# A six-layer decoder kernel: an earlier query copy, tiles side by side in the last stage, tile 0 first at the expert block's ends

## The chip, the cores and the metric

The kernel runs on all 8 cores of one Trainium2 chip. Each core takes 4 of the 32 batches and works alone; nothing passes between cores. The metric is the device time in microseconds (us) of the slowest core. Five engines run their own instruction streams in order: TensorE (PE; its weight loads are PEld), VectorE (DVE), ScalarE (ACT), GpSimd (POOL) and SyncE (SP), which here only issues transfers. They meet at semaphores.

## The reference

Six sublayers follow one another on x (32 batches, 64 positions, 128 features); each ends in `x = layernorm(x + sublayer(x))`, without scale or shift:

- A: linear attention with features elu+1.
- B: attention with 16 heads over the second input (the context), causal mask, with biases.
- C: 6 feed-forward experts of width 512 with relu: 2 shared ones, whose mean is added, and 4 routed ones, weighted by a softmax gate of which the two largest weights are kept.
- D: causal self-attention with 16 heads and rotary embedding.
- E: attention with queries from x over the context, a table of relative biases and a key mask.
- F: the last of 8 experts alone (width 512, gelu), times its softmax probability: `y = (h @ W2 + b2) * probs[:, 7:8]`.

## The kernel before, in words

A core's 256 tokens are two tiles of 128 (t = 0 and 1); a batch is 64 rows, so a tile holds two. Everything is float32, and a float32 matrix product of 128 columns runs as two passes of TensorE. All weights are loaded at the start by SyncE's queue in the order of use. The order of the work is written out by hand, engine by engine; there is no planner.

The normalizations are numbered n = 0 to 5 (after A to F). VectorE takes statistics (`collect`, L929) and their mean and variance (`variance`, L933), and `normalize` (L958) writes x_new. The factor 1/sqrt(variance + eps) comes on one of two ways, called `deviation` in both streams: on ScalarE as Ln and Exp (L714, L719), or on GpSimd as a power (L1193), for which VectorE first adds eps (L937). Before, n = 1, 2, 3 and tile 1 of n = 5 go by ScalarE and the others by GpSimd. TensorE then turns x_new (`turn_x`, L361), ScalarE copies the turned tile into `xT` (`take_xT`, L724), and the next sublayer's products read that.

**Expert block C.** `first_tile` (L581) runs the first expert's four hidden blocks for tile 0 with their outputs while tile 1 is still being normalized; `feed_forward` (L590) runs them for tile 1, then both gates (`gate`, L530), then the other experts' blocks on both tiles at once. ScalarE applies relu and bias (`activate`, L777). VectorE adds each expert's output, weighted, to y_C (`add_sum_C`, L1102), then takes both tiles' statistics (`both_statistics`, L939) and normalizes both.

**Attention D.** `open_rotated` (L396) puts the biases of keys and queries, plain and turned, into PSUM; `project_rotated` (L378) adds the projections. VectorE multiplies by cosine and sine (`rope_products`, L979) and adds (`rope_sum`, L987), in the order: keys of tile 0, then the products of tile 0's queries and of tile 1's keys and queries, then the sums, of which tile 0's queries come first. ScalarE and GpSimd spread the keys over heads (L737, L1235). TensorE's order is masks of tile 0, `project_values` (L387) of both tiles, scores of tile 0, masks and scores of tile 1.

**The body of an attention** (`attention_body`, one on each engine): row maximum of a tile (L994), subtraction (L1008), exponential on ScalarE (L745), turning on TensorE (L433), copies, products with the values (L460), division (L922, L924), output projection (L471). At the end of D's body TensorE projects E's queries (`project`, L373) and computes E's scores (L419) tile by tile; ScalarE copies the projected queries out of PSUM (`take_q`, L726). Tile 1's copy stands in E's body, behind the first exponential:

```
                exponentiate(lay, 0, 0)
                if lay is LAYER_E:
                    take_q(LAYER_E, 1)
                exponentiate(lay, 0, 1)
```

**Last stage F.** `first_tile(1)` and `feed_forward(1)` compute the one expert. `router_shift` (L1070) and `router_weight` (L1078) make the softmax weight on VectorE; GpSimd computes its exponentials as a power of e (L1210), ahead of the deviation of (5, 0) in its stream. The bias is weighted and added to x on VectorE (L1089), then the expert's output (L1131). VectorE finishes tile 0 with its normalization before it begins tile 1's weight. SyncE and ScalarE each store one tile.

`keep_busy` (its product is L304) issues products of a column of zeros that nobody reads.

## Time and profile before

| | |
|---|---|
| runs, median (lowest to highest) | 95.57 us of 3 (95.54 to 96.92) |
| the profiled execution | 94.96 us |
| its span on the slowest core (core 2) | 93.0 us; the cores lie from 92.0 to 93.0 |
| mean granted TensorE clock of the cores | 0.976 to 0.994 of full speed |
| busy on core 2 | PE 80.1 us, DVE 51.6, ACT 48.2, POOL 22.6 |
| transfers | 6.73 MB, nearly all in the first 28 us |

The span runs from the first to the last instruction of a core; the profiled execution's time is 1.96 us longer. PE's busy time counts products that overlap and the fillers of `keep_busy`, so it is no measure of need. What sets the time is read from the chain of waits and, stage by stage, from the timeline. All rows below are of core 2.

### The profile page before, as it was taken

The numbers are of one execution on the slowest core, as the hardware profiler recorded it, in microseconds if no ns is written. First come the engines' busy times: TensorE is split into PE (matmuls) and PEld (weight loads), VectorE is DVE, ScalarE is ACT, GpSimd is POOL, SyncE is SP. The second block draws the span as 40 slices with busy tenths as digits, with TensorE's granted clock in tenths as the row PEclk, the third lists the DMA queues.
The fourth block names the chain that finished last, engine by engine and source line by source line (L and its number), as shares of the span: only waits on it lengthen the run. The fifth ranks groups of instructions, "written<-read, shape, count | busy, mean of one in ns | idle before, by whom it ended". The sixth has DMA issues, their size and how long they took to land.

```text
span 93.0 us, 1862 instructions; the slowest of 8 cores (92.0 to 93.0 us)
## 1 busy us (share of the span) xinstructions
PE 80.1 (86%) x691; PEld 58.7 (63%) x691; DVE 51.6 (56%) x162; ACT 48.2 (52%) x126; POOL 22.6 (24%) x30
## 2 busy tenths in 40 slices
PE   6998997999998999999999999899893999998300
PEld 2694553368676899999999683288521578667200
DVE  0206897997721159420224485988659487445660
ACT  4024087297264575645541658688553498255620
POOL 7411065000007920000000047970000001066500
PEclk9999999999999999999999999999999999999955
DMA  2699999999960000000000000000000000000000
GB/s 58 134 242 292 253 276 309 328 315 275 171 163 0 0 0 4 0 0 0 7 0 0 0 0 0 0 7 0 0 0 0 0 7 0 0 0 0 0 28 28
DMA packets 3049, 6.73 MB, mean 72 GB/s; under 512 B 353, under 2 KB 1633, under 8 KB 3042
## 3 DMA queue, kind: packets, MB, share of 16 engines
q1 hardware_dynamic: 2754, 6.44, 25.7%
q10 hardware_dynamic: 288, 0.20, 0.7%
q8 instruction: 5, 0.08, 0.4%
q14 instruction: 2, 0.02, 0.1%
HBM read 6.50 MB, written 0.13 MB: 71 GB/s over the span
## 4 chain that ended last, share of the span: by engine, by line
PE 67%; DVE 16%; ACT 7%; issue 4%; POOL 2%; POOLq 1%; ACTq 0%
PE ps_s L561 9%; PE ps_s L577 6%; PE ps_m L460 6%; DVE row_max L994 5%; PE ps_s L419 5%; PE ps_s L304 5%; PE ps_m L577 4%; PE ps_t L577 3%; PE ps_t L433 3%; DVE shifted L1008 3%; ACT probs L745 3%; PE ps_s L552 3%; PE ps_m L471 2%; POOL g_exp L1210 2%; DVE heads L924 2%
## 5 line engine op out<-in xcount | busy, mean ns | idle before, releaser
L784 ACT ACTIVATE shifted<-ps_s,pc 128x256 f32<-128x256 f32 (+1 forms) x36 | 14.5, 426 | 11.5 <-PE ps_s L561 8.0
L561 PE MATMUL ps_s<-xT,w_ff 128*128 128x256 f32 x40 | 11.9, 380 | 0.0
L994 DVE TENSOR_REDUCE row_max<-ps_s 128x16 f32<-128x1024 f32 x6 | 7.3, 1220 | 3.3 <-PE ps_s L419 3.3
L1193 POOL TENSOR_TENSOR rstd<-var_eps,minus_half 128x1 f32<-128x1 f32 x5 | 3.0, 596 | 23.1 <-DVE var_eps L937 23.1
L577 PE MATMUL ps_s<-w_ff,shifted 128*128 128x128 f32 x48 | 8.1, 280 | 0.1
L577 PEld LDWEIGHTS ps_s<-w_ff,shifted 128*128 128x128 f32 x48 | 7.4, 191 | 1.1 <-ACT shifted L784 0.5
L1008 DVE TENSOR_TENSOR shifted<-ps_s,row_max 128x512 f32<-128x512 f32 x12 | 7.7, 685 | 0.2
L1244 POOL TENSOR_TENSOR rel_keys<-rel,key_neg 128x1024 f32<-128x1024 f32 x2 | 4.7, 2350 | 12.5 <-DMA rel<-in_rel_table 12.5
L1235 POOL TENSOR_TENSOR k_heads_D<-qkT,pa 128x512 f32<-128x512 f32 x2 | 2.1, 1049 | 22.2 <-DVE qkT L989 22.2
L745 ACT ACTIVATE probs<-shifted 128x512 f32<-128x512 f32 x9 | 5.6, 631 | 3.6 <-DVE shifted L1008 3.6
L419 PE MATMUL ps_s<-k_heads_B,qT 64*64 64x512 f32 x32 | 4.8, 610 | 2.1 <-ACT qT L731 1.5
L433 PE MATMUL ps_t<-pa,probs 128*128 128x128 f32 x36 | 5.7, 281 | 0.6 <-ACT probs L745 0.4
L561 PEld LDWEIGHTS ps_s<-xT,w_ff 128*128 128x128 f32 x40 | 6.1, 192 | 0.0
L433 PEld LDWEIGHTS ps_t<-pa,probs 128*128 128x128 f32 x36 | 4.0, 140 | 2.9 <-ACT probs L745 2.5
L552 PE MATMUL ps_s<-xT,w_ff 128*128 128x128 f32 x32 | 5.4, 291 | 0.4 <-issue 0.4
L304 PE MATMUL ps_s<-nothing 128*128 128x512 bf16 x12 | 4.8, 527 | 0.9 <-POOL nothing L1248 0.9
L714 ACT ACTIVATE log_var<-mean_var,eps 128x1 f32<-128x1 f32 x7 | 2.0, 293 | 6.2 <-DVE mean_var L933 3.8
L577 PEld LDWEIGHTS ps_m<-w_ff,shifted 128*128 128x128 f32 x32 | 4.8, 191 | 0.4
L577 PE MATMUL ps_m<-w_ff,shifted 128*128 128x128 f32 x32 | 4.9, 274 | 0.0
L552 PEld LDWEIGHTS ps_s<-xT,w_ff 128*128 128x128 f32 x32 | 4.2, 191 | 1.0 <-issue 0.6
L577 PE MATMUL ps_t<-w_ff,shifted 128*128 128x128 f32 x32 | 4.6, 283 | 0.1
L1104 DVE SCALAR_TENSOR_TENSOR y_C<-ps_m,g_weights,y_C 128x128 f32<-128x128 f32 x4 | 1.2, 348 | 5.9 <-PE ps_m L577 5.9
(185 smaller groups left out, 168.2 us busy)
## 6 DMA issues: line engine op xcount, KB each, us to landing
w_ff<-in_w_experts SPq DMA_DIRECT2D x7, 512.0 KB, 11.0
pc<-in_pack_c SPq DMA_DIRECT2D x1, 605.0 KB, 8.7
rel<-in_rel_table SPq DMA_DIRECT2D x2, 256.0 KB, 16.4
b<-in_b_rows SPq DMA_DIRECT2D x1, 448.0 KB, 16.3
pb<-in_pack_b SPq DMA_DIRECT2D x1, 289.5 KB, 5.0
pa<-in_pack_a SPq DMA_DIRECT2D x1, 204.5 KB, 3.4
pb<-in_pack_b SPq DMA_DIRECT2D x1, 128.5 KB, 3.5
xT<-in_xT SPq DMA_DIRECT2D x1, 128.0 KB, 2.6
```

What stands on the lines that cost most here:

```text
L304: pe.matmul(bank_[:], nothing[:].broadcast_to([P, P]), nothing[:].broadcast_to([P, 512]), start=True, stop=True)
L419: mm = pe.matmul(ps_s[t][half][batch(b), :], q[rows_, batch(b)], k_heads[lay.name][rows_, t * BT + b, :, :], start=False, stop=True, skip_ ...
L433: mm = pe.transpose(ps_t[half][:, i * P:(i + 1) * P], probs[:, t, first:first + 2, :], ident)
L460: mm = pe.matmul(ps_m[t][batch(b), i * 2 * HV:(i + 1) * 2 * HV], probsT[:, t, i, batch(b)], v_heads[lay.name][:, t * BT + b, i, :], start= ...
L552: pe.matmul(h_bank[j % 3][:, tok(t)], w1(expert(f, 0), j), xT[:, 1 + 3 * f, tok(t)], start=True, stop=True).then_inc(s_mm1, 1)
L561: pe.matmul(h_bank[j % 3][:, 0:N], w1(e, j % FB), xT[:, 1 + 3 * f, :], start=True, stop=True)\
L577: pe.matmul(acc_bank[group][t][:, t * D:(t + 1) * D], h[:, (f * C_BLOCKS + j) % RING, tok(t)], w2(e, j % FB), start=first and (t == 0 or g ...
L745: act.activation(probs[:, t, some, :], shifted[:, t, some, :], ACT.Exp, scale=HD**-0.5 if lay is not LAYER_E else 1.0).then_inc(s_exp, 1)
L784: act.activation(h[:, k % RING, some], h_bank[j % 3][:, some], ACT.Relu if f == 0 else ACT.Gelu, bias=W("C_b1" if f == 0 else "F_b1")[:, j ...
L994: dve.tensor_reduce(row_max[:, t, :], ps_s_tile[t][:].rearrange("p (h k) -> p h k", k=S), AX.X, ALU.max)\
L1008: dve.tensor_tensor(shifted[:, t, some, :], ps_s[t][half][:].rearrange("p (h k) -> p h k", k=S), row_max[:, t, some].unsqueeze(2).broadcas ...
L1244: pool.tensor_tensor(rel_keys[:, t, :, :], rel[:], key_neg[:, t, :].unsqueeze(1).broadcast_to([P, H, S]), ALU.add)\
```

## The change

It has four parts.

1. At the start of the expert block, tile 0's gate is moved into `first_tile`, ahead of the first output, and `turn_x` of tile 1 is moved from behind the last output of tile 0 to in front of it. The factor of (1, 1) goes to GpSimd, ahead of the key mask there.
2. At the end of the expert block, VectorE takes tile 0's statistics, mean and variance before it adds tile 1's last expert, and normalizes tile 0 before it finishes tile 1's variance; the factor of (2, 1) goes to GpSimd. `open_rotated` and `project_rotated` now do one of keys and queries at a time, and TensorE's order begins with what tile 0 needs. Tile 0's scores go ahead of `project_values`. A filler between the two `turn_x` goes.
3. The copy of tile 1's queries for attention E moves to the end of attention D's body on ScalarE, ahead of E's exponentials.
4. In the last stage a product of ones and the bias row opens the accumulation of each tile (`open_last`), so VectorE's bias step goes; two fillers give way. At its entry tile 1's statistics go ahead of tile 0's router step, and `turn_x` of tile 1 ahead of the last output of tile 0. At its end both normalizations follow both variances.

Cut to what is spoken of:

```diff
 EPS = 1e-5
-BY_LOG = (1, 2, 3)
-LAST = (5, 1)
+BY_LOG = ((1, 0), (2, 0), (3, 0), (3, 1), (5, 1))
+BY_POWER = ((0, 0), (0, 1), (1, 1), (2, 1), (4, 0), (4, 1), (5, 0))
 NEG = -(2.0**100)
...
-            def project_rotated(t):
+            def project_rotated(t, i):
...
-            def open_rotated(t):
+            def open_rotated(t, i):
                 pe.wait_ge(s_rows, 16)
-                for i in range(2):
-                    for kind in range(2):
-                        pe.matmul(rotated[t][i][:, kind * P:(kind + 1) * P], R("D_b" + TURNED[i][kind]), ones,
-                                  start=kind == 0, stop=False, skip_group_check=True)
+                for kind in range(2):
+                    pe.matmul(rotated[t][i][:, kind * P:(kind + 1) * P], R("D_b" + TURNED[i][kind]), ones,
+                              start=kind == 0, stop=False, skip_group_check=True)
...
                 else:
-                    keep_busy(ps_t[0], 2)
+                    keep_busy(ps_t[0], 2 if lay is LAYER_B else 1)
+                if lay is LAYER_E:
+                    open_last(0)
                 turn_heads(lay, 1)
...
                     if lay is LAYER_E:
-                        keep_busy(ps_s[1][1], 1)
-                    turn_x(n, 1)
-                    if lay is LAYER_E:
                         gate(1, 1)
...
                 pe.matmul(acc_bank[group][t][:, t * D:(t + 1) * D], h[:, (f * C_BLOCKS + j) % RING, tok(t)],
-                          w2(e, j % FB), start=first and (t == 0 or group == NE), stop=last, skip_group_check=True)\
+                          w2(e, j % FB), start=first and t == 0 and group < NE, stop=last, skip_group_check=True)\
                     .then_inc(s_mm2[t], 1)
+
+            def open_last(t):
+
+                pe.wait_ge(s_b2_in, 16)
+                pe.matmul(acc_bank[NE][t][:, t * D:(t + 1) * D], ones, b2[:, NS + NE, :], start=True, stop=False,
+                          skip_group_check=True)
...
                     hidden_half(f, j, 0)
+                if f == 0:
+                    gate(0, 0)
                 output(f, 0, 0)
...
                 for j in range(1, HALF_BLOCKS):
+                    if j == HALF_BLOCKS - 1:
+                        if f == 1:
+                            open_last(1)
+                        turn_x(1 + 3 * f, 1)
                     output(f, j, 0)
...
                 if f == 0:
-                    for t in range(T):
-                        gate(0, t)
+                    gate(0, 1)
                 for j in range(HALF_BLOCKS):
...
             pe.wait_ge(s_sum_C[T - 1], SHARED_SUM + 3)
-            for t in range(T):
-                open_rotated(t)
+            open_rotated(0, 0)
+            open_rotated(0, 1)
+            open_rotated(1, 0)
             turn_x(2, 0)
-            keep_busy(ps_s[0][0], 1)
+            open_rotated(1, 1)
+            project_rotated(0, 0)
             turn_x(2, 1)
-            for t in range(T):
-                project_rotated(t)
+            project_rotated(0, 1)
+            project_rotated(1, 0)
+            project_rotated(1, 1)
             masks(LAYER_D, 0)
+            for half in range(HALVES):
+                scores(LAYER_D, 0, half)
             for t in range(T):
                 project_values(t)
-            for t in range(T):
-                if t:
-
-                    pe.wait_ge(s_rope_mul, 2 * T)
-                    masks(LAYER_D, t)
-                for half in range(HALVES):
-                    scores(LAYER_D, t, half)
+
+            pe.wait_ge(s_rope_mul, 2 * T)
+            masks(LAYER_D, 1)
+            for half in range(HALVES):
+                scores(LAYER_D, 1, half)
             attention_body(LAYER_D, LAYER_E)
...
                 exponentiate(lay, 0, 0)
-                if lay is LAYER_E:
-                    take_q(LAYER_E, 1)
                 exponentiate(lay, 0, 1)
...
                         activate(lay is LAYER_E, j, t=0)
-                if lay is not LAYER_E:
+                if following:
                     deviation(lay.norm + 1, 1)
...
                 take_xT(lay.norm + 1, 1)
+                if following:
+                    take_q(following, 1)
...
             feed_forward(0)
-            for t in range(T):
-                deviation(2, t)
+            deviation(2, 0)
             take_xT(2, 0)
...
                 dve.bn_aggr(mean_var[:, t, :], stats[:, t, :]).then_inc(s_mean, 1)
-                if n in BY_LOG or (n, t) == LAST:
+                if (n, t) in BY_LOG:
                     return
...
-            def both_statistics(n, y):
-
-                for t in range(T):
-                    dve.wait_ge(s_sum_C[t], SUMS)
-                    dve.bn_stats(stats[:, t, :], y[t]).then_inc(s_stats, 1)
-                for t in range(T):
-                    dve.wait_ge(s_stats, normed(n, t))
-                    dve.bn_aggr(mean_var[:, t, :], stats[:, t, :]).then_inc(s_mean, 1)
-                if n in BY_LOG:
-                    return
-                for t in range(T):
-                    dve.wait_ge(s_mean, normed(n, t))
-                    dve.tensor_scalar(var_eps[:, t, :], mean_var[:, t, 1:2], EPS, None, ALU.add).then_inc(s_var, 1)
-
...
                     seed(1, 0)
-                if lay is LAYER_E:
-                    router_shift(0)
                 dve.wait_ge(s_y, lay.tile(1))
...
                 variance(n, 1)
+                if lay is LAYER_E:
+                    router_shift(0)
                 normalize(n, 1, y_sum[1])
...
                     .then_inc(s_gate, 1)
-                dve.wait_ge(s_gate, first + 3)
-                dve.scalar_tensor_tensor(y_F[:, t, :], b2[:, NS + NE, :], g_probs[:, t, NR - 1:NR],
-                                         x_new[:, 4, t, :], ALU.mult, ALU.add).then_inc(s_sum_F[t], 1)
...
                         add_sum_C(t, SHARED_SUM + e, acc_bank[1 + e][t][:, t * D:(t + 1) * D], g_weights[:, t, e:e + 1])
+                        if e == NE - 1:
+                            dve.wait_ge(s_sum_C[t], SUMS)
+                            collect(2, t, y_C[:, t, :])
+                            if t == 0:
+                                variance(2, 0)
+                normalize(2, 0, y_C[:, 0, :])
+                variance(2, 1)
+                normalize(2, 1, y_C[:, 1, :])
...
                     router_weight(t)
-                    dve.wait_ge(s_sum_F[t], 1)
+                    dve.wait_ge(s_gate, GATE_STEPS + 2 * T + 3 * (t + 1))
                     dve.wait_ge(s_mm2[t], C_BLOCKS + F_BLOCKS)
                     dve.scalar_tensor_tensor(y_F[:, t, :], acc_bank[NE][t][:, t * D:(t + 1) * D],
-                                             g_probs[:, t, NR - 1:NR], y_F[:, t, :], ALU.mult, ALU.add)\
-                        .then_inc(s_sum_F[t], 1)
-                    dve.wait_ge(s_sum_F[t], 2)
+                                             g_probs[:, t, NR - 1:NR], x_new[:, 4, t, :], ALU.mult, ALU.add)\
+                        .then_inc(s_sum_F, 1)
+                    dve.wait_ge(s_sum_F, t + 1)
                     collect(5, t, y_F[:, t, :])
                     variance(5, t)
+                for t in range(T):
                     normalize(5, t, y_F[:, t, :])
...
             feed_forward_C()
-            both_statistics(2, [y_C[:, t, :] for t in range(T)])
-            for t in range(T):
-                normalize(2, t, y_C[:, t, :])
             rope_products(0, 0)
...
             def deviation(n, t):
-                pool.wait_ge(s_var, (n if n == 0 else n - len(BY_LOG)) * T + t + 1)
-                pool.tensor_tensor(rstd[:, t, :], var_eps[:, t, :], minus_half[:], ALU.pow).then_inc(s_rstd, 1)
+                pool.wait_ge(s_var, BY_POWER.index((n, t)) + 1)
+                pool.tensor_tensor(rstd[:, t, :], var_eps[:, t, :], minus_half[:], ALU.pow).then_inc(s_rstd_power, 1)
...
             add_output_bias(LAYER_B)
+            deviation(1, 1)
             add_key_mask()
+            deviation(2, 1)
             for t in range(T):
```

## Rows read from the trace of the kernel before

**Rows 1.** The profile page's part 4: the chain that ended last, by engine, by line.

```profile
PE 67%; DVE 16%; ACT 7%; issue 4%; POOL 2%; POOLq 1%; ACTq 0%
PE ps_s L561 9%; PE ps_s L577 6%; PE ps_m L460 6%; DVE row_max L994 5%; PE ps_s L419 5%; PE ps_s L304 5%; PE ps_m L577 4%; PE ps_t L577 3%; PE ps_t L433 3%; DVE shifted L1008 3%; ACT probs L745 3%; PE ps_s L552 3%; PE ps_m L471 2%; POOL g_exp L1210 2%; DVE heads L924 2%
```

**Rows 2.** The page's part 2: TensorE's granted clock in 40 slices, in tenths of full speed.

```profile
PEclk9999999999999999999999999999999999999955
```

**Rows 3.** Timeline, 26 to 30 us: start, length, engine, line, operation [idle before, releaser].

```profile
26.71 0.30 DVE L929 BATCH_NORM_STATS2 stats<-ps_m 128x6 f32<-128x128 f32 x1 [1.05 <-PE ps_m L471]
...
27.48 0.30 PEld L577 LDWEIGHTS ps_s<-w_ff,shifted 128*128 128x128 f32 x2 [0.26 <-ACT shifted L784]
...
28.40 0.41 DVE L958 TENSOR_SCALAR x_new<-ps_m,mean_var,rstd 128x128 f32<-128x128 f32 x1 [1.17 <-ACT rstd L719]
...
29.67 1.41 PE L552 MATMUL ps_s<-xT,w_ff 128*128 128x128 f32 x8 [0.40 <-issue]
```

**Rows 4.** Timeline, 50 to 57 us: from the expert block's last sum to attention D's scores.

```profile
50.47 0.35 DVE L1104 SCALAR_TENSOR_TENSOR y_C<-ps_t,g_weights,y_C 128x128 f32<-128x128 f32 x1 [0.32 <-PE ps_t L577]
...
51.95 0.77 DVE L958 TENSOR_SCALAR x_new<-y_C,mean_var,rstd 128x128 f32<-128x128 f32 x2 [0.52 <-ACT rstd L719]
...
53.03 0.71 PE L383 MATMUL ps_m<-xT,pc 128*128 128x128 f32 x4
...
54.37 0.53 PEld L383 LDWEIGHTS ps_s<-xT,pc 128*128 128x128 f32 x4
...
55.47 0.75 DVE L989 TENSOR_TENSOR qkT<-rotating 128x128 f32<-128x128 f32 x3
...
56.06 1.09 PE L419 MATMUL ps_s<-k_heads_D,qkT 64*64 64x512 f32 x8
```

**Rows 5.** Timeline: attention B from its row maximum, and attention E from its own.

```profile
16.41 1.22 DVE L994 TENSOR_REDUCE row_max<-ps_s 128x16 f32<-128x1024 f32 x1 [0.62 <-PE ps_s L419]
...
24.76 0.26 DVE L922 RECIPROCAL den_inv<-ps_m 128x16 f32<-128x16 f32 x1 [0.54 <-PE ps_m L460]
...
69.38 1.22 DVE L994 TENSOR_REDUCE row_max<-ps_s 128x16 f32<-128x1024 f32 x1 [0.19 <-PE ps_s L419]
...
72.19 1.19 PE L419 MATMUL ps_s<-k_heads_B,qT 64*64 64x512 f32 x8 [1.54 <-ACT qT L731]
...
73.42 1.23 DVE L994 TENSOR_REDUCE row_max<-ps_s 128x16 f32<-128x1024 f32 x1 [1.50 <-PE ps_s L419]
...
78.93 0.26 DVE L922 RECIPROCAL den_inv<-ps_m 128x16 f32<-128x16 f32 x1 [0.35 <-PE ps_m L460]
```

**Rows 6.** Timeline, 81 to 84 us: the last stage's entry, tile 1's normalization.

```profile
81.01 0.17 DVE L1074 TENSOR_REDUCE g_max<-ps_m 128x1 f32<-128x8 f32 x1 [1.18 <-PE ps_m L538]
...
81.35 0.29 DVE L929 BATCH_NORM_STATS2 stats<-ps_m 128x6 f32<-128x128 f32 x1
...
82.72 0.41 DVE L958 TENSOR_SCALAR x_new<-ps_m,mean_var,rstd 128x128 f32<-128x128 f32 x1 [0.67 <-POOL rstd L1193]
...
82.97 0.30 PEld L577 LDWEIGHTS ps_t<-w_ff,shifted 128*128 128x128 f32 x2 [0.20 <-ACT shifted L784]
...
83.51 0.27 PE L361 MATMUL ps_m<-pa,x_new 128*128 128x128 f32 x1
```

**Rows 7.** Timeline, 85 to 91 us: the last stage's end.

```profile
85.07 1.65 POOL L1210 TENSOR_TENSOR g_exp<-base_e,g_shifted 128x8 f32<-128x8 f32 x1 [0.78 <-DVE g_sum L1082]
...
85.55 0.35 DVE L1089 SCALAR_TENSOR_TENSOR y_F<-b,g_probs,x_new 128x128 f32<-128x128 f32 x1
...
87.95 0.15 DVE L1082 TENSOR_REDUCE g_sum<-g_exp 128x1 f32<-128x8 f32 x1
...
89.36 0.29 DVE L929 BATCH_NORM_STATS2 stats<-y_F 128x6 f32<-128x128 f32 x1
...
90.53 0.34 DVE L958 TENSOR_SCALAR x_new<-y_F,mean_var,rstd 128x128 f32<-128x128 f32 x1 [0.66 <-ACT rstd L719]
```

**Rows 8.** Transfers by line: the output's, KB each, median us from issue to landing.

```profile
result<-x_new ACTq DMA_DIRECT2D x1, 64.0 KB, 1.7
```

More of the change, by code:

```diff
@@ L204, in build @@
             "kh_act", "kh_pool", "vD_mm", "vD", "rope_k", "rope_q")
-        s_rotated, s_rope_mul = names("rotated", "rope_mul")
+        s_rotated = names("rotated_k", "rotated_q")
+        s_rope_mul, = names("rope_mul")
         s_proj, s_q, s_scores, s_max, s_shifted, s_exp, s_turned = names(
@@ L217, in build @@
         s_sum_C = [sem(f"s_sum_C{t}") for t in range(T)]
-        s_sum_F = [sem(f"s_sum_F{t}") for t in range(T)]
+        s_sum_F = sem("s_sum_F")
         s_gate_mm, s_gate, s_gate_exp, s_b2_sum = names("gate_mm", "gate", "gate_exp", "b2_sum")
@@ L376, in project @@
                 pe.matmul(ps_m[t][:, 0:P], W(f"{lay.name}_wq"), source, start=True, stop=True).then_inc(s_proj, 1)
-            def project_rotated(t):
+            def project_rotated(t, i):
                 pe.wait_ge(s_xT, normed(LAYER_D.norm, t))
-                for i in range(2):
-                    for kind in range(2):
-                        mm = pe.matmul(rotated[t][i][:, kind * P:(kind + 1) * P], W("D_w" + TURNED[i][kind]),
-                                       xT[:, LAYER_D.norm, tok(t)], start=False, stop=True, skip_group_check=True)
-                    mm.then_inc(s_rotated, 1)
+                for kind in range(2):
+                    mm = pe.matmul(rotated[t][i][:, kind * P:(kind + 1) * P], W("D_w" + TURNED[i][kind]),
+                                   xT[:, LAYER_D.norm, tok(t)], start=False, stop=True, skip_group_check=True)
+                mm.then_inc(s_rotated[i], 1)
             def project_values(t):
@@ L714, in deviation @@
                 act.activation(log_var[:, t, :], mean_var[:, t, 1:2], ACT.Ln, bias=eps[:]).then_inc(s_log, 1)
-                if (n, t) == LAST:
-                    act.wait_ge(s_log, len(BY_LOG) * T + 1)
-                else:
-                    act.wait_ge(s_log, (n - BY_LOG[0]) * T + t + 1)
-                act.activation(rstd[:, t, :], log_var[:, t, :], ACT.Exp, scale=-0.5)\
-                    .then_inc(s_rstd_last if (n, t) == LAST else s_rstd, 1)
+                act.wait_ge(s_log, BY_LOG.index((n, t)) + 1)
+                act.activation(rstd[:, t, :], log_var[:, t, :], ACT.Exp, scale=-0.5).then_inc(s_rstd_log, 1)
             def take_xT(n, t):
```

19 lines of the change are left out of this document (9 added, 10 removed).

## The prediction, written before the changed kernel was run

> **What bounds the kernel now.** I read the chain of waits first. TensorE holds 67% of it and VectorE 16%; the expert block's products (L561, L577) are its largest lines, and the row maxima and subtractions of the attentions (L994, L1008) stand on it too [rows 1]. So the expert block goes at TensorE's pace, the attentions go from hand to hand. The granted clock of TensorE says whether that pace is the full one: it is at nine tenths or more in 38 slices and at half in the last two, when nothing is left to multiply [rows 2]. Then I read the timeline where the diff edits, to see what each edited wait waits for.
>
> At the expert block's start, tile 1's statistics begin at 26.71 and its normalization at 28.40, held by ScalarE's factor; the first product that reads tile 1 starts at 29.67 with TensorE idle 0.40 before it [rows 3]. At the block's end VectorE adds tile 1's last expert at 50.47 after idling 0.32, normalizes both tiles from 51.95, and D's scores start at 56.06 [rows 4]. In attention E the second tile's scores start at 72.19; TensorE had been idle for 1.54 and the copy of the queries released it; VectorE then idled 1.50 before the second maximum [rows 5]. At the last stage's entry tile 1's statistics start at 81.35 behind a router step that waited for the gate until 81.01, and the turn of tile 1 starts at 83.51 behind an output and a filler [rows 6]. At its end tile 1's exponentials end at 86.72 (85.07 + 1.65), yet VectorE sums them only at 87.95, because tile 0's normalization stands before that [rows 7].
>
> **The change part by part.** All times are on the scale of the trace before.
>
> Expert block, start. GpSimd's way from statistics to normalization takes 82.72 - 81.35 = 1.37 [rows 6], ScalarE's here took 1.69 [rows 3]. So x of tile 1 starts at 28.08 and is complete at 28.49 (0.41 later). From a complete x to the first product that reads it I take 0.70: tile 0 before D is complete at 51.95 + 0.38, its projection starts at 53.03 [rows 4]. That gives 29.19. TensorE must be free for the turn: twelve passes lie between 53.03 and 54.37, 0.112 each [rows 4], so tile 0's gate, two products of two passes, costs 0.45. It stands where the first output's weights waited 0.26 for ScalarE [rows 3], so that output comes 0.19 later, at 27.67; with eight passes (two outputs more and a hidden block) the turn is reached at 28.56, 0.07 behind x. Hence 0.43 earlier at 29.67. The output that the turn overtakes fills TensorE's wait for the copy. Later the moved gate is missing from TensorE's stream: another 0.45. Together 0.88; ends 0.45 (the gate alone) and 0.93. The waiting instruction on GpSimd has the key mask queued behind it, which only the seeding of attention E's scores needs: nothing.
>
> Expert block, end. Tile 0's sum ends at 50.15 (50.47 - 0.32). Statistics at 50.19, and by ScalarE 1.17 from statistics to normalization (90.53 - 89.36) [rows 7]: x of tile 0 at 51.36, complete 51.74, 0.59 earlier. Tile 1's variance follows that: 51.74 + 1.37 - 0.29 (the statistics, done before) = 52.82, complete 53.20 against 52.72 before, 0.48 later. Its keys are projected from 53.90 and its queries 0.45 after, at 54.35, as before at 54.37. As VectorE multiplies tile 1's queries before it sums tile 0's, the sums stay at 55.47, the first of three done at 55.72 [rows 4]. The scores began only at 56.06, the value projections standing before them; now they follow the sum. So 0.34. Ends: 0.59, all of tile 0's lead, and -0.48, all of tile 1's lag. GpSimd's key spreading stands behind the new power, but VectorE normalizes tile 1 before any key is ready: nothing.
>
> Attention E. Copying the queries where they are projected lets tile 1's scores run while VectorE reduces tile 0. TensorE was idle from 70.65, so the projection was done by then; the exponential that now stands behind the copy needs the maximum of 69.38 + 1.22 and a subtraction, and is not kept. How much comes through is read off attention B, which has both scores in time: from its first row maximum to tile 1's division it takes 24.76 - 16.41 = 8.35, E took 78.93 - 69.38 = 9.55 [rows 5]. So 1.20; ends 1.0 (part of it caught by ScalarE's copies) and 1.50, VectorE's whole idle.
>
> Last stage, entry. Tile 1's statistics skip the two router instructions: at least 0.34 earlier (81.35 - 81.01), x complete by 82.79. The turn skips the last output's wait of 0.20 and its two passes (0.22) and the filler (0.21, what is left of 82.97 to 83.51 after 0.11 for the load), and gets the bias product, two passes, before it: 83.10, later than x, so 0.41 [rows 6]. The trace has no product of a bias row into this bank; the nearest are these two-pass products, 0.22, with nothing below as two passes must run; the first tile's replaces a filler of 0.21 in a wait. Ends 0.34 and 0.57. The router's step of tile 0 is late instead; its weight has until 85.
>
> Last stage, end. VectorE takes tile 1's sum at 86.75 instead of 87.95: 1.20. It is free then: tile 0's sum starts at 85.55 in place of the bias step, and 1.1 brings it through the variance to 86.65. The bias step that goes is 0.35 and a gap of 0.03. So 1.58 [rows 7]. Both tiles are now stored 0.4 apart. A transfer takes 1.7 [rows 8]; if the second waited for all of the first it would cost 1.3, if not, nothing. I take nothing: 64 KB in 1.7 us is 38 GB/s, far below the 240 GB/s of the first 28 us (6.73 MB), so the time is mostly not carrying.
>
> There is a rule against more work of GpSimd beside VectorE. In [rows 7] the bias step reads two operands from SBUF at 85.55, inside GpSimd's power of 85.07 to 86.72, and takes 0.35 without waiting. The Trainium skill, "SBUF — State Buffer", section "Who interferes with whom", says that a VectorE instruction with two SBUF inputs and a GpSimd instruction that reads SBUF contend, and that the second to start waits for the whole of the first. By that rule the step would have started at 86.72; by this row it does not, and the sum stands.
>
> Sum: 0.88 + 0.34 + 1.20 + 0.41 + 1.58 = 4.41. The profiled execution took 94.96, so 90.55 for its like; the median of the runs is 95.57, 0.61 above it, and from the median it is **91.2 us**. That the other cores differ from this one by an offset from the first stages only, I assume.
>
> **The rivals.**
>
> D pays. If tile 1's lag of 0.48 passes on to D's scores, since VectorE holds tile 0's query sum behind tile 1's products, 0.34 + 0.48 are lost: 92.0. For it: that order in VectorE [rows 4]. Against: the value projections' place is free in any case. 0.05.
>
> The expert block does not pass on its start. If ScalarE's activations and not tile 1's x release its loop, 0.88 is lost: 92.1. Against: TensorE's lines on the chain [rows 1]. 0.05.
>
> GpSimd locks VectorE. If VectorE's steps of tile 0 in the last stage had to wait for the power that ends at 86.72, their 1.1 would come after it: 92.3. The row at 85.55 is against [rows 7]. 0.03.
>
> The copy does nothing: tile 1's scores wait for something else that was late too, such as the seed in their bank. 91.2 + 1.2 = 92.4. Against: the releaser of 72.19 [rows 5]. 0.03.
>
> The clock falls (the other side). A filler goes between D's turns, and TensorE then waits for tile 1's x (from 52.89, tile 0's keys done, to 53.20). If the granted clock fell to 1.2 GHz there and stayed until E's row maximum at 69.38, 16.4 us at 67% TensorE would add up to 11: 102 at the most. It decides from 4.4 us of TensorE on the chain at half clock, 6.6 us of span. Against: the wait of 1.54 before 72.19 left the clock up [rows 2, 5], and the new one is 0.3. The Trainium skill, "TensorE: Matmul & The Clock Gate", section "HAM oscillation", warns that pauses between bursts of products bring the half clock back; the slices agree at the end of the kernel only. 0.07, of which 0.04 long enough for over 2%.
>
> **How the numbers follow.** Forecast 0.75, the five rivals 0.23, and 0.02 for a loss that I don't see and that leaves the time where it was. Of this kernel about 2%, 1.9 us, can be told from no change. The forecast and the first four rivals are beyond that: faster 0.91. Same: 0.02 + 0.03 of the clock = 0.05. Slower 0.04. The lower ends (0.45, 0, 1.0, 0.34, 1.2) give 3.0, so 92.6, which takes in four rivals; the upper (0.93, 0.59, 1.5, 0.57, 1.58) give 5.2, so 90.4, and the profiled execution's 0.6 below the median is worth some of that again. Range 90.0 to 92.7.
>
> **What would show it.** In the changed trace, on its own scale: the product that reads tile 1 (L552) 2.5 us after tile 1's statistics, not 2.96; x of tile 0 before D 0.6 earlier against the last expert's sum, D's scores without value projections ahead; in E, 8.35 from first maximum to tile 1's division, and no copy inside; tile 1's exponential sum right behind GpSimd's power; clock at nine tenths until the tail. I am wrong where E's ruler stays near 9.5, or tile 1's factor is late for D, or TensorE shows idle time ahead of the expert block's loop.

## The result

The changed kernel takes **90.28 us**, the median of 4 runs (90.18 to 90.39), the kernel before, run beside it, 96.06: a ratio of 0.940, 95% interval 0.931 to 0.950. A second set of runs gave 90.32 against 96.17, ratio 0.941 (0.938 to 0.944). Forecast were 91.2, within 90.0 to 92.7. Comparisons here leave out executions more than 1.5% above the shortest of their kernel, or with one half of the chip at a lower clock; where all executions are counted, it is said.

The page of the profile, parts 2 and 4 (TensorE's granted clock in 40 slices; the chain that ended last, by engine), for [rows 1, 2]:

```profile
PEclk9999999999999999999999999999999999999999
...
PE 76%; DVE 11%; ACT 5%; issue 2%; POOL 2%; ACTq 0%; POOLq 0%
```

TensorE's share of the chain rose from 67% to 76% and VectorE's fell from 16% to 11%.

To compare the kernels stage by stage I lay five distances over each trace, each between two instructions that both kernels have: **block** (tile 1's statistics ahead of the expert block to the last expert's sum of tile 0), **D start** (from there to attention D's first row maximum), **E** (E's first row maximum to tile 1's division), **entry** (from there to tile 1's exponentials on GpSimd) and **tail** (from there to the last normalization). Between D start and E lies D's body, 12.13 before and 12.14 after. On all eight cores each agrees within 0.02, in either kernel.

| us | block | D start | E | entry | tail | sum |
|---|---|---|---|---|---|---|
| before | 23.09 | 7.45 | 9.55 | 6.14 | 5.46 | |
| after | 22.27 | 7.03 | 8.29 | 5.65 | 3.87 | |
| fall | 0.82 | 0.42 | 1.26 | 0.49 | 1.59 | 4.58 |
| predicted | 0.88 | 0.34 | 1.20 | 0.41 | 1.58 | 4.41 |

The profiled executions differ by 94.96 - 90.18 = 4.78 and the spans by 93.0 - 88.0 = 5.0; what the spans have beyond 4.58 lies ahead of the block (0.27, where cores of one execution differ by more) and behind the start of the last normalization (2.47 before, 2.31 after). The medians differ by 5.8, and that last 1.2 is the question for the experiments.

Timeline after, 26 to 30 us (start, length, engine, line, operation, in brackets the idle time before and its releaser), which answers [rows 3]:

```profile
26.44 0.30 DVE L936 BATCH_NORM_STATS2 stats<-ps_m 128x6 f32<-128x128 f32 x1 [1.05 <-PE ps_m L470]
...
27.83 0.41 DVE L951 TENSOR_SCALAR x_new<-ps_m,mean_var,rstd 128x128 f32<-128x128 f32 x1 [0.69 <-POOL rstd L1189]
...
28.32 0.31 PE L362 MATMUL ps_m<-pa,x_new 128*128 128x128 f32 x1
28.49 0.49 PE L575 MATMUL ps_s<-w_ff,shifted 128*128 128x128 f32 x2
...
29.03 1.41 PE L550 MATMUL ps_s<-xT,w_ff 128*128 128x128 f32 x8
```

GpSimd's factor releases the normalization of tile 1 1.39 behind its statistics, the turn follows, the overtaken output fills the wait for the copy, and tile 1's first product starts 2.59 behind the statistics, not 2.96.

The same view, 48 to 56 us, for [rows 4]:

```profile
48.71 0.35 DVE L1094 SCALAR_TENSOR_TENSOR y_C<-ps_t,g_weights,y_C 128x128 f32<-128x128 f32 x1 [0.94 <-PE ps_t L575]
...
50.26 0.35 DVE L951 TENSOR_SCALAR x_new<-y_C,mean_var,rstd 128x128 f32<-128x128 f32 x1
...
51.56 0.35 DVE L951 TENSOR_SCALAR x_new<-y_C,mean_var,rstd 128x128 f32<-128x128 f32 x1 [0.67 <-POOL rstd L1189]
...
52.10 0.42 DVE L975 TENSOR_TENSOR rotating<-ps_m,pc 128x256 f32<-128x256 f32 x1 [0.19 <-PE ps_m L383]
...
53.40 0.42 DVE L975 TENSOR_TENSOR rotating<-ps_m,pc 128x256 f32<-128x256 f32 x1 [0.20 <-PE ps_m L383]
...
54.18 0.68 DVE L982 TENSOR_TENSOR qkT<-rotating 128x128 f32<-128x128 f32 x3
...
54.52 1.19 PE L418 MATMUL ps_s<-k_heads_D,qkT 64*64 64x512 f32 x8 [0.28 <-DVE qkT L982]
```

The tiles are normalized 1.30 apart, and the scores wait for nothing but the sum that they read. The products at 52.10 are of tile 0's keys, those at 53.40 of tile 1's, for which VectorE idles 0.20; the sums at 54.18 stand behind both. Before, tile 0's key products stood here:

```profile
53.78 0.42 DVE L982 TENSOR_TENSOR rotating<-ps_m,pc 128x256 f32<-128x256 f32 x1 [1.07 <-PE ps_m L383]
```

Attention E, for [rows 5]:

```profile
67.88 1.23 DVE L987 TENSOR_REDUCE row_max<-ps_s 128x16 f32<-128x1024 f32 x1 [0.19 <-PE ps_s L418]
...
68.98 0.27 ACT L739 COPY qT<-ps_m 128x128 f32<-128x128 f32 x1 [0.58 <-PE ps_m L377]
...
69.30 0.31 PEld L418 LDWEIGHTS ps_s<-k_heads_B,qT 64*64 64x64 f32 x8 [0.53 <-ACT qT L739]
...
70.53 1.23 DVE L987 TENSOR_REDUCE row_max<-ps_s 128x16 f32<-128x1024 f32 x1
...
76.17 0.26 DVE L929 RECIPROCAL den_inv<-ps_m 128x16 f32<-128x16 f32 x1 [0.35 <-PE ps_m L459]
```

The copy comes 1.10 behind the first maximum's start. In the row of the scores' weights the wait for it is 0.53, where it was 1.93 before; the row of the products, which waited 1.54, shows none. VectorE's 1.50 ahead of the second maximum are gone.

The last stage, for [rows 6, 7]:

```profile
78.01 0.30 DVE L936 BATCH_NORM_STATS2 stats<-ps_m 128x6 f32<-128x128 f32 x1 [0.95 <-PE ps_m L470]
...
79.38 0.41 DVE L951 TENSOR_SCALAR x_new<-ps_m,mean_var,rstd 128x128 f32<-128x128 f32 x1 [0.33 <-POOL rstd L1189]
...
80.03 0.39 PE L582 MATMUL ps_t<-b,row 128*128 128x128 f32 x2
...
80.26 0.27 PE L362 MATMUL ps_m<-pa,x_new 128*128 128x128 f32 x1
...
81.82 1.65 POOL L1206 TENSOR_TENSOR g_exp<-base_e,g_shifted 128x8 f32<-128x8 f32 x1 [0.85 <-DVE g_sum L1075]
...
83.50 0.16 DVE L1075 TENSOR_REDUCE g_sum<-g_exp 128x1 f32<-128x8 f32 x1
...
85.69 0.35 DVE L951 TENSOR_SCALAR x_new<-y_F,mean_var,rstd 128x128 f32<-128x128 f32 x1 [0.43 <-ACT rstd L728]
```

GpSimd's exponentials end at 83.47 and VectorE sums them at 83.50. Tile 1's x is complete at 79.79, yet its turn starts at 80.26, behind the bias product.

### The profile page after: what moved, and what is told of

Read it like the earlier page. It is cut to its first block, busy times and chain, and to the rows that moved or that the text cites. A ratio compares the mean times of both kernels' runs of the same rounds, so it can differ in the third digit from the quotient of the medians.

```text
span 88.0 us, 1860 instructions; the slowest of 8 cores (87.2 to 88.0 us)
## 1 busy us (share of the span) xinstructions
PE 79.5 (90%) x692; PEld 58.8 (67%) x692; DVE 52.9 (60%) x162; ACT 47.8 (54%) x122; POOL 23.7 (27%) x32
## 4 chain that ended last, share of the span: by engine, by line
PE 76%; DVE 11%; ACT 5%; issue 2%; POOL 2%; ACTq 0%; POOLq 0%
PE ps_s L559 10%; PE ps_m L459 7%; PE ps_s L575 6%; PE ps_s L418 5%; PE ps_s L305 4%; PE ps_t L432 4%; PE ps_m L575 4%; PE ps_s L550 3%; PE ps_t L575 3%; DVE row_max L987 3%; PE ps_m L470 3%; PE ps_m L305 2%; POOL g_exp L1206 2%; DVE heads L931 2%; DVE shifted L1001 2%
## 5 line engine op out<-in xcount | busy, mean ns | idle before, releaser
L1189 POOL TENSOR_TENSOR rstd<-var_eps,minus_half 128x1 f32<-128x1 f32 x7 | 4.1, 584 | 48.5 <-DVE var_eps L944 48.5
L305 PE MATMUL ps_s<-nothing 128*128 128x512 bf16 x10 | 4.0, 554 | 0.9 <-POOL nothing L1244 0.9
L575 PEld LDWEIGHTS ps_t<-w_ff,shifted 128*128 128x128 f32 x32 | 4.1, 191 | 0.3 <-ACT shifted L792 0.3
L772 ACT COPY probsT<-ps_t 128x512 f32<-128x512 f32 x6 | 3.5, 587 | 0.7 <-PE ps_t L432 0.4
```

The costliest lines, as they stand in the source:

```text
L305: pe.matmul(bank_[:], nothing[:].broadcast_to([P, P]), nothing[:].broadcast_to([P, 512]), start=True, stop=True)
L575: pe.matmul(acc_bank[group][t][:, t * D:(t + 1) * D], h[:, (f * C_BLOCKS + j) % RING, tok(t)], w2(e, j % FB), start=first and t == 0 and g ...
```

## The experiments

My theory was that the five distances add up to the time and that each term has the cause that the prediction gave it; the rivals stand in the expectations. Where a distance isn't mentioned, it stayed within 0.02. A time without a number of runs is of one run.

**One part undone or done alone.** The copy of E's queries back to its old place, and, in the kernel before, the copy alone moved (the same edit the other way):

```diff
                 exponentiate(lay, 0, 0)
+                if lay is LAYER_E:
+                    take_q(LAYER_E, 1)
                 exponentiate(lay, 0, 1)
...
                 take_xT(lay.norm + 1, 1)
-                if following:
-                    take_q(following, 1)
```

> The changed kernel with the copy of tile 1's queries put back behind attention E's first exponential. Ruler: from E's first row maximum to tile 1's division, 9.55 us before the change and 8.29 after it. If the copy alone holds VectorE idle, the ruler goes back to 9.5 and the time rises by 1.2 to 1.3 over the changed kernel's 90.3, to 91.5. Rival: the other parts have made room and part of the stall is hidden; then the ruler stays at 8.9 or less and the time at 90.9 or less.

> The kernel before with the earlier copy of tile 1's queries alone. If this part needs none of the others, E's ruler falls from 9.55 to 8.3 and the time by 1.2 to 1.3. Rival: without the other parts something else is late in E (the seed, the keys); then the ruler stays above 9 and the time falls by less than 0.6.

The copy put back: 93.26 us (two runs), 1.8 more than the theory's figure. E is 9.55 on four cores, as expected, and 11.12 to 11.20 on the other four (2, 3, 5, 7). The copy alone: 93.37 against 96.37 beside it (one run each), a fall of 3.0 where 1.2 to 1.3 was expected; E falls by 1.26, to 8.29, on every core. So the copy gives 1.26 by the distances and up to 3 by the time.

The kernel with the copy put back, core 2: TensorE's timeline, then windows of 2 us (length, PE busy and its count, granted clock, share and rate of DMA):

```profile
70.86 1.62 PE L418 MATMUL ps_s<-k_heads_B,qT 64*64 64x512 f32 x8 [1.53 <-ACT qT L739]
72.42 1.11 PE L432 MATMUL ps_t<-pa,probs 128*128 128x128 f32 x4
...
68.00:70.00 2.00, 1.19 (x6) 1.00 0.00 0
70.00:72.00 2.00, 1.14 (x8) 0.87 0.00 0
72.00:74.00 2.00, 2.00 (x11) 0.50 0.00 0
74.00:76.00 2.00, 2.00 (x37) 0.78 0.00 0
```

The same kernel in the same execution, core 0:

```profile
70.19 1.19 PE L418 MATMUL ps_s<-k_heads_B,qT 64*64 64x512 f32 x8 [1.54 <-ACT qT L739]
71.31 0.66 PE L432 MATMUL ps_t<-pa,probs 128*128 128x128 f32 x4
...
70.00:72.00 2.00, 1.81 (x13) 1.00 0.00 0
72.00:74.00 2.00, 1.94 (x38) 1.00 0.03 8
74.00:76.00 2.00, 1.92 (x21) 1.00 0.00 0
```

Both cores wait 1.53 or 1.54 for the copy. Behind it core 2's clock falls to 0.50, the lower level of 1.2 GHz, the scores take 1.62 instead of 1.19 and the turned probabilities 1.11 instead of 0.66; core 0 keeps 1.00. That is the 1.6 us between 9.55 and 11.2. The Trainium skill, "TensorE: Matmul & The Clock Gate", section "HAM oscillation", warns that pauses between bursts of products bring the half clock back. The pauses of its example are longer than this one; these rows agree with the warning on four cores of eight.

**The wait filled.** That the wait itself lets the clock fall was tried in the kernel before, with the copy left late and fillers run in the wait:

```diff
                     project(following, 1)
-                    keep_busy(ps_t[0], 1)
+                    keep_busy(ps_t[0], 7)
```

> The kernel before with one edit: seven fillers instead of one behind attention E's second projection of queries, 0.21 us each by the fillers beside other products, so about 1.26 us of TensorE's wait of 1.54 for the copy of the queries is filled with products and some 0.3 stays. The copy itself stays late. Theory (the wait lets TensorE's clock fall on some cores in some executions, and this is what the median lost beyond the sum of the prediction): from E's first row maximum to the second tile's division it takes 9.55 on all eight cores, no granted clock under 0.95 between 68 and 78 us on any core, and the time falls by 0.7 to 1.7 us against the kernel before, though nothing on the chain is shorter. Rival (the lower clock comes from elsewhere, as from the neighbours' work or the chip's state at that moment): the stretch shows 11.1 to 11.2 on some cores as without fillers and the time stays within 0.3 of the kernel before. If the fillers themselves were in the way, 9.55 would rise by what they stand past the copy, at most 0.2.

```profile
69.48 1.69 PE L304 MATMUL ps_t<-nothing 128*128 128x512 bf16 x7
...
71.40 1.19 PE L419 MATMUL ps_s<-k_heads_B,qT 64*64 64x512 f32 x8 [0.23 <-ACT qT L731]
```

The row is TensorE's timeline on core 2: 0.23 of the wait is left. E stays 9.55 to 9.57 on every core at a granted clock of 1.00 from 70 to 78 us. Over all executions the median is 94.93 (10 runs) against 96.18 (13 runs of the kernel before beside it): 1.25 less, with nothing on the chain shorter. Per core, the kernel before had 18 spans of 93.5 us and more among 104, all at a mean clock of 0.975 or less. The filled kernel had two among 80 (93.5 at 0.994, 94.4 at 0.985), neither at such a clock; where they come from is open. The mean clock alone is no sharp sign: with the copy put back, the four cores that fell show 0.968 to 0.981 and the others 0.985 to 0.991. The comparison, in which only three of the ten executions of before with such a span stand, finds no difference: ratio 0.998 (0.992 to 1.003). So this set shows that the long spans at a lower clock went with the fill, and not by how much the median fell.

**The changed kernel again**, unedited:

> The changed kernel itself, unedited, beside the others. Theory (the kernel before lost 1 to 1.6 us wherever a core's clock fell in attention E's wait, and the changed kernel has no such wait): no core of any execution with a mean granted clock of 0.975 or less, executions between 90.1 and 90.5, while the kernel before has such a core in about half of its executions; against the executions of before without such a core (94.6 to 95.1) the fall is 4.4 to 4.7, the prediction's 4.41. Rival (the clock falls on some core whatever the kernel): such cores in the changed kernel too, and executions of 91.5 and more.

Median 90.32; seven of eight executions lie between 89.80 and 90.45 (two of them below the 90.1 that was expected) with no core of over 88.4 us. The eighth (98.59) had the four cores of one half of the chip at 0.83 to 0.88, so "no core of any execution" did not hold; what lowered them is open. Of the kernel before beside it, ten of ten executions (95.57 to 96.57) had at least one core of 93.5 to 94.6 us at a clock of 0.976 or less; its other cores end by 93.0. Of the executions of before whose cores are recorded here, those without such a core took 94.55, 94.67, 95.05 and, the profiled one, 94.96: mean 94.81. The changed kernel's other eleven executions, four of the first set and seven of this, have the mean 90.23. The difference is 4.6, and the five distances add up to 4.58; with four executions half a microsecond apart on one side, the agreement is good to some tenths. The expected range of 4.4 to 4.7 holds. Such a core was in 20 of the 23 executions of before in the last two sets, more than the half expected.

**The last stage.** Tile order (each tile finished before the next), and the bias on VectorE instead of by products:

```diff
                     variance(5, t)
-                for t in range(T):
                     normalize(5, t, y_F[:, t, :])
```

> The changed kernel, with tile 0 normalized before tile 1's weight begins, as it was before the change; the bias stays with the matrix product. Ruler: from the start of tile 1's exponentials on GpSimd to tile 1's last normalization, 5.46 before and 3.87 after. Tile 0's power now becomes ready while GpSimd is still at tile 1's exponentials, so it starts when those end; power 0.56 and normalization 0.35 then stand before tile 1's sum: ruler 4.7 to 4.8, time 91.2. Rival, the split of the prediction's sum (1.20 for the order, 0.38 for the bias step): ruler 5.1, time 91.5.

91.28 us, tail 4.68. Three rows of its timeline, core 2:

```profile
81.17 1.64 POOL L1205 TENSOR_TENSOR g_exp<-base_e,g_shifted 128x8 f32<-128x8 f32 x1 [0.86 <-DVE g_sum L1075]
...
83.40 0.34 DVE L951 TENSOR_SCALAR x_new<-y_F,mean_var,rstd 128x128 f32<-128x128 f32 x1 [0.67 <-POOL rstd L1188]
83.66 0.15 DVE L1075 TENSOR_REDUCE g_sum<-g_exp 128x1 f32<-128x8 f32 x1
```

The exponentials end at 82.81 and wait until 83.66 for tile 0's normalization. The order is worth 0.81 beside the bias product. It was priced 1.20; the 0.85 from 82.81 to 83.66 is what stands there now that the bias step, 0.35 and a gap, is gone ahead of tile 0.

```diff
-                    dve.scalar_tensor_tensor(y_F[:, t, :], acc_bank[NE][t][:, t * D:(t + 1) * D],
-                                             g_probs[:, t, NR - 1:NR], x_new[:, 4, t, :], ALU.mult, ALU.add)\
+                    dve.scalar_tensor_tensor(y_F[:, t, :], b2[:, NS + NE, :], g_probs[:, t, NR - 1:NR],
+                                             x_new[:, 4, t, :], ALU.mult, ALU.add).then_inc(s_sum_F, 1)
...
+                    dve.scalar_tensor_tensor(y_F[:, t, :], acc_bank[NE][t][:, t * D:(t + 1) * D],
+                                             g_probs[:, t, NR - 1:NR], y_F[:, t, :], ALU.mult, ALU.add)\
```

> The changed kernel with the bias step back on VectorE (0.38 for each tile), the tiles still side by side; the product that opened the bank is replaced by a filler for tile 0 and left out for tile 1. Both steps lie on the path: tile 0's makes its variance end 0.28 after tile 1's exponentials, tile 1's adds 0.38: ruler of the last stage's end 3.87 to 4.5, time 91.0. Rival 1: only tile 1's own step counts, ruler 4.25, time 90.7. Rival 2, GpSimd locks VectorE: tile 0's bias step reads two operands from SBUF beside GpSimd's power; if it has to wait for the end of that power, it takes over 1 us instead of 0.35 and the ruler is 5 or more.

90.85 us, tail 4.43 and entry 5.43: the product saves 0.56 in the tail and costs 0.22 in the entry, 0.34 in all. Tile 0's bias step, two operands from SBUF, beside GpSimd's power (core 2):

```profile
81.66 1.64 POOL L1201 TENSOR_TENSOR g_exp<-base_e,g_shifted 128x8 f32<-128x8 f32 x1 [0.63 <-DVE g_sum L1067]
...
82.13 0.35 DVE L1120 SCALAR_TENSOR_TENSOR y_F<-b,g_probs,x_new 128x128 f32<-128x128 f32 x1
```

It takes 0.35, as at 85.55 in [rows 7].

**The block's and D's starts.** Tile 0's gate back; tile 1's turn back behind the last output, at both blocks; tile 1's factors on ScalarE; D's value projections first:

```diff
-                if f == 0:
-                    gate(0, 0)
                 output(f, 0, 0)
...
                 if f == 0:
+                    gate(0, 0)
                     gate(0, 1)
```

> The changed kernel with tile 0's gate of the expert block back behind tile 1's hidden blocks. By the prediction's split of the expert block's 0.88 (0.43 for the earlier turn and GpSimd's power, 0.45 for the gate that leaves TensorE's later stream) it takes 22.27 + 0.45 = 22.7 from tile 1's statistics to the last expert's sum of tile 0. Rival (the gate's place only fills a wait that would be there anyway, so the turn carries all): 22.3 to 22.4. Second rival (without the gate in it the wait at the start is reached earlier, and the turn comes forward): under 22.6 with the product of tile 1 less than 2.5 us after the statistics. Time 90.3 to 90.9.

Block 22.72, 0.45 longer, as expected; 90.88 us.

```diff
                 for j in range(1, HALF_BLOCKS):
                     if j == HALF_BLOCKS - 1:
                         if f == 1:
                             open_last(1)
-                        turn_x(1 + 3 * f, 1)
                     output(f, j, 0)
+                turn_x(1 + 3 * f, 1)
```

> The changed kernel with tile 1's turn back behind the last output of the first half, at both expert blocks. By the prediction the overtaken output fills TensorE's wait for the copy of the turned tile, so an output behind it costs what its two passes take, 0.22: from tile 1's statistics to the last expert's sum of tile 0 22.27 + 0.22 = 22.5, and the entry 5.65 + 0.22 = 5.87 (the bias product stays ahead). Rival (tile 1's x comes late enough that the output runs in the wait for it): 22.3 and 5.65 to 5.7. Time 90.3 to 90.8.

Block 22.73, entry 5.93: 0.46 and 0.28 longer where 0.22 each was expected, 91.13 us. Its timeline on core 2, from tile 1's statistics:

```profile
26.26 0.30 DVE L936 BATCH_NORM_STATS2 stats<-ps_m 128x6 f32<-128x128 f32 x1 [1.05 <-PE ps_m L470]
...
28.64 0.27 PE L362 MATMUL ps_m<-pa,x_new 128*128 128x128 f32 x1
...
29.32 1.41 PE L550 MATMUL ps_s<-xT,w_ff 128*128 128x128 f32 x8 [0.40 <-issue]
```

The first product that reads tile 1 comes 0.47 later against the statistics (3.06, not 2.59): the output stands ahead of the turn, and TensorE then idles 0.40 with nothing to fill the wait for the copy.

```diff
-BY_LOG = ((1, 0), (2, 0), (3, 0), (3, 1), (5, 1))
-BY_POWER = ((0, 0), (0, 1), (1, 1), (2, 1), (4, 0), (4, 1), (5, 0))
+BY_LOG = ((1, 0), (1, 1), (2, 0), (2, 1), (3, 0), (3, 1), (5, 1))
+BY_POWER = ((0, 0), (0, 1), (4, 0), (4, 1), (5, 0))
```

> The changed kernel with tile 1's deviations ahead of the expert block and of attention D on ScalarE again (logarithm and exponential) instead of GpSimd's power. By the prediction's rows ScalarE takes 1.69 from statistics to normalization there and GpSimd 1.37, so the block's start loses 0.3: 22.27 + 0.3 = 22.6 at the first. At D's start ScalarE is free and takes 1.17, with no step of VectorE between, so tile 1 comes 0.2 earlier; tile 0 sets the first maximum, so 7.03 stays and D's body falls by 0.2 or stays at 12.14. Rival (TensorE, not x, sets the turn at the block's start): 22.27 stays. Time 90.3 to 90.7.

Block 22.57, the 0.30 expected; D start 7.10, where 7.03 was to stay; body 12.14, 90.34 us. At D tile 1 is normalized 0.20 earlier, as expected, but ScalarE's two functions now stand ahead of the copy of tile 0's turned tile, which comes 0.20 later against the last sum. GpSimd's power is worth 0.30 at the block and 0.07 at D, with this order on ScalarE.

```diff
-            for half in range(HALVES):
-                scores(LAYER_D, 0, half)
             for t in range(T):
                 project_values(t)
+            for half in range(HALVES):
+                scores(LAYER_D, 0, half)
```

> The changed kernel with D's value projections put back ahead of the scores of tile 0. The prediction's step said that these projections alone held the scores back 0.34 behind the sum that they read: then from the last expert's sum of tile 0 to D's first row maximum it takes 7.03 + 0.34 = 7.37 (before: 7.45). Rival (tile 0's earlier statistics carry the gain): it stays at 7.03 to 7.1. All other stretches as in the changed kernel: 22.27, 12.14, 8.29, 5.65, 3.87. Time 90.2 to 90.7.

D start 7.25, 90.79 us: between the theory's 7.37 and the rival's 7.03. The projections' place is 0.22 of the 0.42. The other 0.20 is what is left of tile 0's lead, as worked out in the next section.

**GpSimd beside VectorE.** Tile 0's query sum ahead of tile 1's products, while GpSimd spreads keys:

```diff
             rope_products(0, 1)
+            rope_sum(0, 1)
             rope_products(1, 0)
             rope_products(1, 1)
-            rope_sum(0, 1)
             rope_sum(1, 1)
```

> The changed kernel with VectorE's sum of tile 0's rotated queries put right behind their products, ahead of tile 1's products. VectorE's sum reads two operands from SBUF, and GpSimd spreads keys with instructions that read SBUF from about 52.9 to 54.0 us. Theory (such pairs wait for each other as the gate's weight did for GpSimd's addition of the key mask, 0.17 become 0.69 to 2.19): the sum, 0.29 alone, takes about 0.8 and ends with GpSimd's instruction; D's scores of tile 0 come 0 to 0.1 earlier and tile 1's products 0.5 to 0.8 later, so from the last expert's sum to D's first row maximum 6.95 to 7.05, and D's body may grow by up to 0.5. Rival (no waiting, as the bias step of the last stage did not wait beside GpSimd's power): the sum takes 0.29, D's start falls to 6.6 to 6.8, and tile 1's products are 0.3 later, which D's body (12.14) hides. Time 90.6 by the theory, 89.9 by the rival.

```profile
52.87 1.05 POOL L1231 TENSOR_TENSOR k_heads_D<-qkT,pa 128x512 f32<-128x512 f32 x1 [1.41 <-DVE qkT L982]
...
53.17 0.89 DVE L982 TENSOR_TENSOR qkT<-rotating 128x128 f32<-128x128 f32 x1
```

Core 2's timeline: the sum takes 0.89 instead of 0.29 (0.89 or 0.90 on cores 0, 4 and 6 too) and ends 0.14 behind GpSimd's instruction. So it waited, as the theory said. D start still falls, to 6.79, which is the rival's figure, and D's body grows from 12.14 to 12.37: by the distances nothing is gained (90.08 us in one run).

**A better version.** The second bias product moved into an earlier wait:

```diff
                 if f == 0:
                     gate(0, 0)
+                else:
+                    open_last(1)
                 output(f, 0, 0)
...
                     if j == HALF_BLOCKS - 1:
-                        if f == 1:
-                            open_last(1)
                         turn_x(1 + 3 * f, 1)
```

> The changed kernel with the second bias product of the last stage moved from the place ahead of tile 1's turn to the place ahead of the first output, where the outputs' weights waited 0.25 for ScalarE. Theory (those two passes stand between tile 1's x and its turn, as the kernel with the bias on VectorE showed with an entry of 5.43): the entry, from tile 1's division to its exponentials, falls from 5.65 to 5.43, all else stays as in the changed kernel (tail 3.87), and the time is 0.2 below it, 90.0 to 90.1. Rival (the product delays the first outputs by as much as it frees the turn): 5.6 to 5.7 and the same time.

Entry 5.43 on every core, all else as in the changed kernel; 90.16 us (89.91 to 90.31, 6 runs), ratio to the kernel before 0.939 (0.936 to 0.941) where the changed kernel has 0.941 beside it. The trace shows the 0.22; the times alone don't tell the two apart.

## Why the prediction came out as it did

**The total and its step from the profiled execution to the median.** The sum was 4.41 and the distances give 4.58. The forecast subtracted the sum from the median, assuming "that the other cores differ from this one by an offset from the first stages only". That step failed, and with it the size of **attention E's 1.20**: where the clock stays up the copy is worth 1.26, and on a core where it falls in the wait, 1.26 + 1.6 = 2.8, as the copy put back shows. The slowest of eight cores sets the time, so the median of before carried 96.17 - 94.81 = 1.36 of it, and 90.3 came out instead of 91.2. That these cores of before fell in this wait is concluded from the copy put back and from the filled kernel; the last section says what no trace shows. The sentence that the wait "left the clock up" was read from one execution, in which it was true. The upper end of E's range, 1.50, missed the mechanism as well. And the sign "no copy inside" did not come: the copy stands at 68.98, inside E, and E is 8.29 all the same, near attention B's 8.35.

**The range.** The upper ends of all five terms gave 90.4, and 90.28 lies below that. The range held because it allowed something more for the 0.6 between the profiled execution and the median; it had the direction but no mechanism for it, so that much is luck. Its other end was reckoned too narrow: D start's lower end was worked out as -0.48 and added up as 0.

**Expert block.** 0.88 was said, 0.82 came. The moved gate is 0.45 as worked out. The earlier turn is 0.37 instead of 0.43 (the prediction's own steps, 29.67 - 29.19 - 0.07, give 0.41): from complete x (28.24) to the first product it took 0.79, not the 0.70 taken from attention D's start, because the overtaken output's two products still ran when the copy was done. Turn and power need each other: undone alone they cost 0.46 and 0.30, together 0.37.

**D start.** 0.42 instead of 0.34, and the reason given was half of it. The step that failed is "the sums stay at 55.47": against the last expert's sum of tile 0 (49.80 before, 48.71 after) they came 5.47 behind instead of 5.67. Tile 0's key products started 0.59 earlier against it (3.39 behind, not 3.98), and from them to the sums it took 2.08 instead of 1.69, as VectorE had to wait for tile 1's projections: 0.20 of the lead is left. The lag of tile 1 had been put too long: its x starts 2.85 behind that sum, not 3.02, since its variance overlapped tile 0's normalization (the 0.95 between the two steps was priced at 1.08). The projections' place was then worth 0.22, not 0.34.

**Entry.** 0.49 instead of 0.41. Tile 1's statistics came 1.84 behind its division, not 2.42 as before, 0.58 earlier instead of the 0.34 of the two router steps. The bias product took back 0.22, the price predicted for it, and the last experiment got that back.

**Tail.** 1.59 against 1.58. The order first and the bias second were priced 1.20 and 0.38; taken out one at a time they cost 0.81 and 0.56 (0.34 with the entry). Each covers part of the other, so only the sum means something. The second transfer cost nothing that shows: the end lies 2.31 behind the start of the last normalization, 2.47 before.

**The rivals.** None came as a time. The mechanism of "D pays" was there: VectorE held tile 0's query sum behind tile 1's products, which cost 0.39, but tile 0's lead of 0.59 covered it. The block passed its start on, GpSimd's power held no step of VectorE, and the clock kept nine tenths in all slices of core 2. The clock rival had its mechanism in the wrong kernel: it looked for a new wait that might cost the clock, and the wait that did, as far as the runs show, was the one that the change removes. The rule of the ports had been weighed by a single row; the last section has others.

## What to carry to other kernels

A wait of TensorE on the critical path can cost more than its length: look at the granted clock behind it on every core and in several executions before pricing its removal, and fill with products what can't be removed. On several cores the median is the slowest core's, so a sum read from one execution is subtracted from an execution of that kind, not from the median. Where two edits of one stage cover each other, price the stage between two fixed instructions and leave the split open.

## What the runs showed of the hardware

- In one execution all eight cores had the same TensorE wait of 1.53 or 1.54 us; behind it the clock fell on four of them and stayed up on the other four. What decides is open. That the filled kernel has no core of 93.5 us and more at such a clock in 80 spans ties it to the wait; the profiled execution of the kernel before itself does not show the fall. Some executions of before also held a single core of 95.9 or 96.0 us at 0.96, more than 1.6 can explain; these were not profiled and stay open. The copy put back ran on another chip than the filled kernel and the second set of the changed one.
- VectorE and GpSimd wait for each other at some instructions and not at others. Changed kernel, core 2, timeline:

```profile
28.58 4.66 POOL L1240 TENSOR_TENSOR rel_keys<-rel,key_neg 128x1024 f32<-128x1024 f32 x2 [0.78 <-DMA rel<-in_rel_table]
...
32.57 0.69 DVE L1048 TENSOR_TENSOR g_probs<-g_exp,g_inv 128x8 f32<-128x8 f32 x1
```

  The gate's 128x8 step takes 0.17 alone and 0.69 here, ending with GpSimd's addition (33.24); on core 4 it took 2.19. The kernel before had it too, on cores 4 and 6 (2.14, 1.08). The block has one length on all cores of each kernel (22.27, 23.09 before), so it is off the path. With the 0.89 of the query sum, GpSimd's additions and key products do hold a VectorE step with two SBUF operands. The Trainium skill, "SBUF — State Buffer", section "Who interferes with whom", says that of any GpSimd instruction that reads SBUF, and these rows agree. Beside the 128x8 power the bias step took its plain 0.35 in two kernels, against that rule. Whether the operation or its few elements make the difference wasn't tried. The prediction judged the rule by the power's row alone.
